# A mask row spread by TensorE, loads in parts, and key products of two heads side by side, in the opening of a cross-attention kernel

**Trace summary.** How to read it: one execution, slowest core, us unless ns; L and a number is a source line. 1 busy time by engine, 2 the same in 40 slices (tenths; PEclk the granted TensorE clock), 3 DMA queues, 4 the chain that set the end, 5 groups by cost and what they waited for, 6 DMA issues and landing times.

```text
span 220.5 us, 4207 instructions; the slowest of 8 cores (219.1 to 220.5 us)
## 1 busy us (share of the span) xinstructions
PE 208.5 (95%) x1621; PEld 169.8 (77%) x1621; DVE 126.5 (57%) x329; ACT 117.5 (53%) x264; POOL 30.8 (14%) x46
## 2 busy tenths in 40 slices
PE   7999899999999999999999999999999799999891
PEld 6997788879978978899997587567777557858491
DVE  0159986568659747323036918898971503265663
ACT  2157866777649956505443931067788233054643
POOL 3003930020000330076000005700000000000000
PEclk9999999999999999999999999999999999999997
DMA  5983399990000000011434442598000000000000
GB/s 77 295 218 66 115 345 348 319 349 11 0 3 0 0 0 3 0 46 32 71 61 68 67 71 43 197 305 267 4 3 0 4 0 0 4 0 0 0 3 19
DMA packets 9238, 18.82 MB, mean 85 GB/s; under 512 B 1946, under 2 KB 6530, under 8 KB 8706
## 3 DMA queue, kind: packets, MB, share of 16 engines
q1 hardware_dynamic: 9218, 18.55, 30.0%
HBM read 16.22 MB, written 0.10 MB: 74 GB/s over the span
## 4 chain that ended last, share of the span: by engine, by line
PE 76%; DVE 14%; ACT 6%; issue 2%; POOL 0%; DVEq 0%; ACTq 0%; POOLq 0%
PE ps L539 11%; PE ps L514 7%; PE ps L523 7%; PE ps L445 6%; PE ps L792 5%; PE ps L806 5%; PE ps L862 4%; DVE wide L1336 3%; DVE negmin L1469 3%; PE ps L475 3%; PE ps L758 3%; PE ps L879 3%; PE ps L943 2%; PE ps L922 2%; PE ps L623 2%
## 5 line engine op out<-in xcount | busy, mean ns | idle before, releaser
L539 PE MATMUL ps<-pt,split 128*128 128x384 f32 (+5 forms) x144 | 35.8, 362 | 0.8 <-DVE pt L1357 0.8
L1080 ACT ACTIVATE pt<-ps 128x384 fp32r<-128x384 f32 (+5 forms) x48 | 23.6, 502 | 19.5 <-PE ps L523 19.4
L1357 DVE TENSOR_TENSOR pt<-ps,pt 128x384 fp32r<-128x384 f32 (+5 forms) x48 | 27.1, 569 | 11.7 <-ACT pt L1080 11.4
L514 PE MATMUL ps<-split,qr 128*128 128x512 f32 (+3 forms) x117 | 31.5, 398 | 0.2 <-DVE negmin L1336 0.2
L1188 ACT ACTIVATE wide<-ps 128x400 f32<-128x400 f32 (+1 forms) x48 | 20.8, 504 | 14.4 <-PE ps L792 14.4
L1336 DVE CUSTOM_DVE_ANT_0 wide<-ps,bias 128x512 f32<-128x512 f32 (+3 forms) x39 | 24.7, 653 | 5.3 <-PE ps L514 5.2
L539 PEld LDWEIGHTS ps<-pt,split 128*128 128x128 f32 (+1 forms) x144 | 23.9, 189 | 4.6 <-DVE pt L1357 2.4
L523 PE MATMUL ps<-ident,wide 128*128 128x128 f32 (+1 forms) x156 | 25.0, 273 | 0.6 <-ACT wide L1073 0.6
L1469 DVE TENSOR_REDUCE negmin<-ps 128x1 f32<-128x512 f32 (+1 forms) x39 | 23.3, 648 | 2.9 <-PE ps L758 2.4
L523 PEld LDWEIGHTS ps<-ident,wide 128*128 128x128 f32 (+1 forms) x156 | 19.3, 137 | 5.3 <-issue 1.4
L514 PEld LDWEIGHTS ps<-split,qr 128*128 128x128 f32 (+1 forms) x117 | 19.8, 185 | 3.1 <-issue 0.6
(11 more groups left out here) (234 smaller groups left out, 327.9 us busy)
## 6 DMA issues: line engine op xcount, KB each, us to landing
early<-in_gu SPq DMA_DIRECT2D x4, 688.0 KB, 9.0
early<-in_w SPq DMA_DIRECT2D x2, 1024.0 KB, 14.4
wqkv<-in_qkv SPq DMA_DIRECT2D x2, 768.0 KB, 16.0
split<-bias SPq DMA_DIRECT2D x32, 45.1 KB
early<-in_down SPq DMA_DIRECT2D x2, 640.0 KB, 11.5
early<-in_wq SPq DMA_DIRECT2D x1, 1024.0 KB, 8.3
early<-in_wo SPq DMA_DIRECT2D x1, 1024.0 KB, 12.5
wgate<-in_wgate SPq DMA_DIRECT2D x2, 512.0 KB, 9.7
```

The source lines that it names most:

```text
L514: last = pe.matmul(dst, w[:, col:col + m], v[:, k0:k1], start=i == 0, stop=i == 2)
L539: last = pe.matmul(ps[:, 6, 0:w], lh[0:kr, c, :], rh[0:kr, tt % RING, 0:w], start=c == 0 and i == 0, stop=c == CHUNKS - 1 and i == 2)
L1080: act.activation(pthi[0:kr, tt % RING, 0:w], ps[0:kr, 3 + tt % RING, 0:w], ACT.Copy).then_inc(a["pt_hi"], 1)
L1357: dve.tensor_tensor(ptlo[0:kr, tt % RING, 0:w], ps[0:kr, 3 + tt % RING, 0:w], pthi[0:kr, tt % RING, 0:w].bitcast(FP32), ALU.subtract).then ...
```

**Old kernel.**

- Time, 3 runs: 222.15 us median (222.03 to 224.12)
- Profiled execution: 222.28 us, span 220.5 us on the slowest core
- PE, DVE, ACT, POOL busy: 95%, 57%, 53%, 14% of the span
- q's matmuls L445: start, busy: 10.01 us, 3.79 us
- products with the key weights L497: start, busy: 13.64 us, 2.90 us
- first scores L514, first mask step L1336: 16.24 us, 17.38 us
- GpSimd subtraction, 128x512 (L1628): 1.29 us
- first transposes of exponentials L523: 27.41 us

**Task.**

```
qn  = layernorm(x, ln_q_g, ln_q_b)
q   = (qn @ Wq) * 64**-0.5                 # 100 x 1024
k,v = split(context @ Wkv)                 # 1444 x 1024 each
sim = einsum('bhid,bhjd->bhij', q, k)      # 16 heads x 100 x 1444
sim = where(mask[:, None, None, :], sim, -inf)
out = softmax(sim) @ v ; x = x + tanh(attn_gate) * (out @ Wo)
```

**Patch.** The mask comes as one row on one partition instead of on 128; GpSimd turns it into fp32r, three matmuls over one row spread it over the partitions in PSUM, and ScalarE makes the bias from there, before q. wq comes in two halves of its columns and ctxT in its three pieces, each with its own semaphore. The constant matmuls ahead of q go from 9 to 3, then the mask's three, then 4. ScalarE evicts the first half of q and VectorE the second, whole, not in block form; a product with the key weights takes one head over 64 rows, two heads on the two halves of the rows (16 matmuls of 100 columns instead of 8 of 200). GpSimd, which no longer zeroes the block form, makes the low part of the context's last piece. Several later loads share a semaphore.

```diff
-EARLY = (3, 2, 9)
+EARLY = (3, 2, 3, 4)
...
+        QK_AT = [(0, 0), (4, 0), (6, 0), (6, 2 * S)]
+        QK_SENT = [4, 8, 16, 16]
+
+        def q0_views(xq):
+            b, c0 = QK_AT[xq]
+            hi, lo = (w[:, 4 * S * xq:4 * S * (xq + 1)].rearrange("p (i odd t) -> p odd i t", i=2, odd=2) for w in (qhi, qlo))
+            return hi, lo, ps[:, b:b + 2, c0:c0 + 2 * S].rearrange("p odd (i t) -> p odd i t", i=2)
...
-            ld(wq, ins["wq"], "wq")
+            ld(mask_u8, ins["mask"].partition_broadcast(1), "mask")
+            for n in range(2):
+                cols = slice(n * F0 // 2, (n + 1) * F0 // 2)
+                ld(wq[:, :, cols], ins["wq"][:, :, cols], f"wq{n}")
             ld(wk0, ins["wk0"], "wk0")
-            ld(rawT[:, :], ins["ctxT"], "ctxT")
-            ld(mask_u8, ins["mask"].partition_broadcast(P), "mask")
-            ld(ident[:, :], ins["ident"], "mask")
+            for j, (k0, k1) in enumerate(PIECES):
+                ld(rawT[:, k0:k1], ins["ctxT"][:, k0:k1], f"ctxT{j}")
+            ld(ident[:, :], ins["ident"], "ctx")
...
             start_clock(EARLY[2])
+            pe.wait_ge(mask_row_ok, 2)
+            for j, (k0, k1) in enumerate(PIECES):
+                pe.matmul(ps[:, 4 + j, 0:k1 - k0], ones_row, mask_row[:, k0:k1], start=True, stop=True)\
+                  .then_inc(mask_mm, 1)
+            start_clock(EARLY[3])
             pe.wait_ge(norm_ok, 2)
-            pe.wait_ge(load["wq"], 16)
             for m in range(M0):
+                if m % 4 == 0:
+                    pe.wait_ge(load[f"wq{m // 4}"], 16)
...
             pe.wait_ge(load["wk0"], 16)
+            pe.wait_ge(A0["bias"], NP)
             for xq in range(QP):
-                if xq % 2 == 0:
-                    pe.wait_ge(ev["q0"], xq // 2 + 1)
-                    pe.wait_ge(q0_odd, xq // 2 + 1)
+                if xq == 0:
+                    pe.wait_ge(ev["q0"], 1)
+                elif xq == 2:
+                    pe.wait_ge(q0_right, 1)
                 for i in range(2):
-                    m = 2 * xq + i
-                    last = pe.matmul(ps[:, 4 + xq, 2 * i * S:2 * (i + 1) * S], wk0[:, m, :], qbd[:, m, :, :],
-                                     start=True, stop=True)
-                last.then_inc(A0["q_mm"], 1)
+                    m, (b, c0) = 2 * xq + i, QK_AT[xq]
+                    for odd in range(2):
+                        r = slice(DH0 * odd, DH0 * (odd + 1))
+                        pe.matmul(ps[:, b + odd, c0 + i * S:c0 + (i + 1) * S], wk0[r, m, :], qh[r, m, :],
+                                  start=True, stop=True).then_inc(A0["q_mm"], 1)
...
-            for half in range(2):
-                act.wait_ge(mm["q0"], half + 1)
-                act.activation(qbd[0:DH0, 4 * half:4 * half + 4, 0, :],
-                               ps[0:DH0, 2 + half, 0:4 * S].rearrange("p (m t) -> p m t", m=4), ACT.Copy, scale=DH0 ** -0.5)\
-                   .then_inc(ev["q0"], 1)
+            for j, (k0, k1) in enumerate(PIECES):
+                act.wait_ge(mask_mm, j + 1)
+                act.activation(bias[:, k0:k1], ps[:, 4 + j, 0:k1 - k0], ACT.Identity, bias=negbig[:, 0:1], scale=BIG)\
+                   .then_inc(a["bias"], 1)
...
-            act.wait_ge(load["ctxT"], 16)
+            q0_out()
+            q0_hi(0)
             t0_hi(0)
-            q0_hi(0)
             t0_hi(1)
             t0_hi(2)
 
-            act.wait_ge(load["mask"], 32)
-            for k0, k1 in PIECES:
-                act.activation(bias[:, k0:k1], mask_u8[:, k0:k1], ACT.Identity, bias=negbig[:, 0:1], scale=BIG)\
-                   .then_inc(a["bias"], 1)
             for xq in range(1, QP):
                 q0_hi(xq)
...
+            q0_lo(0)
             t0_lo(0)
-            q0_lo(0)
             t0_lo(1)
-            t0_lo(2)
...
-            pool.memset(qbd, 0.0).then_inc(consts, 1)
-            pool.wait_ge(consts, 3)
+            pool.tensor_copy(ones_row, ones[0:1, :]).then_inc(mask_row_ok, 1)
+            pool.wait_ge(load["mask"], 16)
+            pool.tensor_copy(mask_row, mask_u8).then_inc(mask_row_ok, 1)
             a = A0
-            pool.wait_ge(load["ctx"], 32)
+            k0, k1 = PIECES[NP - 1]
+            pool.wait_ge(a["t_hi"], NP)
+            pool.tensor_tensor(tlo[:, k0:k1], rawT[:, k0:k1], thi[:, k0:k1].bitcast(FP32), ALU.subtract).then_inc(t_lo_end, 1)
+            pool.wait_ge(load["ctx"], 48)
```

More of the change, by code:

```diff
@@ L165, in build_layers @@
         khi, klo = bias[:, :].bitcast(FP32R), early[:, 0:SK].bitcast(FP32R)
-        qbd = outT[:, :].rearrange("p (m i t) -> p m i t", m=M0, i=2)
+        qh = outT[:, 0:M0 * S].rearrange("p (m t) -> p m t", m=M0)
         qhi, qlo = qr[:, 0, :], qr[:, 1, :]
@@ L173, in build_layers @@
         unused = big8[:, :, :].rearrange("p m t -> p (m t)")[:, 0:3 * D].rearrange("p (n d) -> p n d", n=3)
-        mask_u8 = wide[:, 6, 0:SK // 4].bitcast(U8)
+        mask_u8 = wide[0:1, 6, 0:SK // 4].bitcast(U8)
+        mask_row, ones_row = thi[0:1, :], tlo[0:1, 0:P]
         wq = early[:, 0:2048].rearrange("p (c n) -> p c n", c=C)
@@ L241, in build_layers @@
         load = {n: sem(f"load_{n}") for n in [
-            "x", "consts", "pos", "ctxT", "wq", "wk0", "gates", "mask", "ctx", "wv0", "wo", "w12", "qkv", "rot", "d1", "l1att", "kst0", "kst1", "kst2", "kst3",
+            "x", "consts", "pos", "ctxT0", "ctxT1", "ctxT2", "wq0", "wq1", "wk0", "mask", "ctx", "wv0", "mid", "rot", "d1", "l1att", "kst0", "kst1", "kst2", "kst3",
             "mem", "gu", "down"]}
-        consts = sem("consts")
+        consts, t_lo_end = sem("consts"), sem("t_lo_end")
+        mask_row_ok, mask_mm = sem("mask_row_ok"), sem("mask_mm")
         mean_mm, centred, squared, var_mm = sem("mean_mm"), sem("centred"), sem("squared"), sem("var_mm")
@@ L247, in build_layers @@
         var_ln, tok_ok, gfold = sem("var_ln"), sem("tok_ok"), sem("gfold")
-        gates_ok, q0_odd, pos_ok, cossin_mm, cossin_ok, vm_ok = (
-            sem(n) for n in ("gates_ok", "q0_odd", "pos_ok", "cossin_mm", "cossin_ok", "vm_ok"))
+        gates_ok, q0_right, pos_ok, cossin_mm, cossin_ok, vm_ok = (
+            sem(n) for n in ("gates_ok", "q0_right", "pos_ok", "cossin_mm", "cossin_ok", "vm_ok"))
         DENSE = ["q0", "o0", "f1", "f2", "qk", "rt", "vt", "d1", "cq", "cd", "gu", "dn",
@@ L354, in _ @@
             ld(hmask4[:, :], ins["hmask4"], "pos")
-            ld(tgate[:, :], ins["gates"].partition_broadcast(P), "gates")
+            ld(tgate[:, :], ins["gates"].partition_broadcast(P), "wv0")
             ld(wv0, ins["wv0"], "wv0")
-            ld(wo, ins["wo"], "wo")
-            ld(w1, ins["w1"], "w12")
-            ld(w2, ins["w2"], "w12")
+            ld(wo, ins["wo"], "mid")
+            ld(w1, ins["w1"], "mid")
+            ld(w2, ins["w2"], "mid")
             for e in range(2):
-                ld(wqkv[:, e, :, :], ins["qkv"][e], "qkv")
+                ld(wqkv[:, e, :, :], ins["qkv"][e], "mid")
             for e in range(2):
@@ L508, in s0_piece @@
                     pe.wait_ge(a["q_lo"], min(QP, (col + m - 1) // (4 * S) + 1))
-                if n < NP:
+                if n < NP - 1:
                     pe.wait_ge(a["t_lo"], n + 1)
+                elif n == NP - 1:
+                    pe.wait_ge(t_lo_end, 1)
                 wait(pe, a["s_neg"], n - NP + 1)
@@ L565, in _ @@
                     s0_piece(0, u, j)
-            pe.wait_ge(load["mask"], 32)
+            pe.wait_ge(load["ctx"], 48)
             for k in range(len(UNITS0)):
@@ L590, in _ @@
                     if k == len(UNITS0) - 1 and s == C0_STEP:
-                        pe.wait_ge(load["wv0"], 16)
+                        pe.wait_ge(load["wv0"], 32)
                         pe.wait_ge(a["o_ev"], k)
@@ L602, in o0_rows @@
                 return last
-            pe.wait_ge(load["wo"], 16)
+            pe.wait_ge(load["mid"], 16 * 5)
             pe.wait_ge(gfold, C + 1)
@@ L618, in _ @@
             last.then_inc(mean_mm, 1)
-            pe.wait_ge(load["w12"], 32)
+            pe.wait_ge(load["mid"], 16 * 5)
             for c in range(C):
@@ L641, in _ @@
             pe.wait_ge(xe_l, 1)
-            pe.wait_ge(load["qkv"], 32)
+            pe.wait_ge(load["mid"], 16 * 5)
             for m in range(4):
@@ L1041, in _, with q0_out @@
             a = A0
-            act.wait_ge(consts, 3)
-            for half in range(2):
-                act.wait_ge(mm["q0"], half + 1)
-                act.activation(qbd[0:DH0, 4 * half:4 * half + 4, 0, :],
-                               ps[0:DH0, 2 + half, 0:4 * S].rearrange("p (m t) -> p m t", m=4), ACT.Copy, scale=DH0 ** -0.5)\
-                   .then_inc(ev["q0"], 1)
+            for j, (k0, k1) in enumerate(PIECES):
+                act.wait_ge(mask_mm, j + 1)
+                act.activation(bias[:, k0:k1], ps[:, 4 + j, 0:k1 - k0], ACT.Identity, bias=negbig[:, 0:1], scale=BIG)\
+                   .then_inc(a["bias"], 1)
+            def q0_out():
```

(30 more changed lines are left out.)

**Outcome.** Slower: a run takes 0.88% more time than it did.

The changed kernel took 224.12 us (median of 10 runs, 223.89 to 224.98) against 222.03 us before: 1.0088 times the time, 95% interval 1.0065 to 1.0111. The forecast was 221.2 us.

The account below looks back on a forecast made before the run. The first 17 us were taken as bound by TensorE's queue, then a serial chain to VectorE's first mask step; 0.7 + 0.2 = 0.9 us saved turns 222.15 into 221.2 us, range 220.1 to 222.3.

Parts of the forecast that it names:

- TensorE's queue sets the start of q, not wq's landing: Opening, before q: TensorE's queue of constants and mask matmuls lets q begin near 10.4 us, 0.35 us later than before.
- The clock is fast by 10.5 us whatever stands ahead of q: Opening: the slow start lasts until about 10.5 us, so q, begun near 10.4 us, runs at the fast rate.
- q's matmuls at the fast rate take 2.7 us, so 0.7 us is gained: q's sixteen matmuls: 2.7 us at the fast rate instead of 3.80, so q ends near 13.1 us, 0.7 us earlier.
- From q's end to the first mask step 0.2 us is saved: Evictions and splits between q and VectorE's first mask step, 3.57 us before: work taken off ScalarE and VectorE saves about 0.2 us.
- The way to the other side: Before q: one-row matmuls or a gap delay the fast clock; q runs slow for 5.3 us, kernel about 223.9 us; chance 0.08.

**Why the prediction was wrong.**

The main cause is TensorE's clock. Three matmuls over one row (the mask spread over the partitions) stand among the constants whose purpose is to keep TensorE working ahead of q. On some cores the clock then rises from 1.2 to 2.4 GHz only at about 13 us, in the course of q; two of eight cores did so in the profiled execution, and by their spans about three in ten over the runs. The slowest core sets the time. There q took 4.66 us instead of 3.80 and ended at 15.59 us instead of 13.81, and the kernel ended 1.8 us later by the spans, 2.1 us by the clock of the runs. With the same three matmuls widened to 128 rows, 127 of them zeros, the changed kernel took 222.26 us instead of 224.12, 0.9992 times the kernel before. With three of nine constants made one-row in the kernel before, and nothing else changed, it took 1.0111 times as long, with all nine 1.0195 times.

On the late core q ends 2.17 us later than on a long core of the kernel with 128 rows (13.42 us). About 1.5 us of that are the clock: 1.11 us in q, 0.4 us in the constants, of which eight records ran slow instead of four. Some 0.6 us are time that the one-row matmuls take themselves at the slow rate: 0.29 us in the three (1.50 against 1.21 us), 0.3 us more until the first constant behind them is done. Why they take longer no run shows.

By the Trainium skill, "TensorE: Matmul & The Clock Gate", section "What's actually happening", the gate follows how busy TensorE has been recently, and its window runs freely and doesn't start anew with a kernel, so that the moment of the rise varies. The second half agrees: in one execution of the kernel before, the nine constants took 2.20 us on one core and 4.02 on another. The first half, read as plain busy time, doesn't: TensorE was busy in full in every window of core 1 from 6 to 16 us, and the clock still came late. The rows that a matmul uses matter here.

Point by point:

- **TensorE's queue sets the start of q, not wq's landing.** Right on the late cores: q started at 10.93 us on the slowest (forecast 10.4), although wq's first half had landed by 8.7 us. The queue was mis-sized: the seven constants took 1.33 + 2.00 = 3.33 us, not 3.0, and the mask's three 1.50, not 1.2, both for the one-row matmuls' own time. On the other six, whose clock was early, q began at 8.1 to 9.0 us, against 8.6 to 10.0 us on the eight cores before; that the time of the slowest core doesn't see.
- **The clock is fast by 10.5 us whatever stands ahead of q.** This step failed, and it decided the sign: on two cores the clock rose only at about 13 us, 2.5 us later than the forecast had it. The forecast took the moment of the rise, read in one core of the kernel before, as fixed in time. It depends on what TensorE does before it, and differs from core to core.
- **q's matmuls at the fast rate take 2.7 us, so 0.7 us is gained.** Wrong in size, and by itself it took the whole gain away. The 3.80 us of before was the fast rate already: with the change, a core whose clock was fast well before q took 3.71 us for it. The error is one of counting. A window counts every record that touches it, and q's matmuls overlap (each lasts 0.275 us), so that those that cross an edge count twice; the first window has none that reach in. The windows of q's 32 records alone, in the kernel before, core 5 (PE busy (x), PEld busy (x), PEclk, DMA share, GB/s):

```profile
10.00:11.00 1.00, 0.99 (x9) 1.00 (x10) 1.00 1.08 343
11.00:12.00 1.00, 1.00 (x12) 1.00 (x11) 1.00 0.97 279
12.00:13.00 1.00, 1.00 (x12) 1.00 (x11) 1.00 0.94 243
13.00:14.00 1.00, 0.80 (x8) 0.63 (x6) 1.00 1.00 184
```

The counts add up to 41 for 32 records. Nine, in the first window, is near the true fast rate (32 in 3.79 us, 8.4 a microsecond). The forecast took twelve for the fast rate and nine for a slow start.

- **From q's end to the first mask step 0.2 us is saved.** It became 19.27 - 15.59 = 3.68 us instead of 3.57. The 16 key products (of q with the key weights) over 64 rows took 2.03 us instead of 2.90, but only the first quarter (0.67 us) is waited for. Behind it the high part of the products (0.51), their low part (0.57) and the context's low part (0.65) stand one after another, and only then come the scores (0.95). The work taken from VectorE and ScalarE was in part not on this path, and in its place TensorE waited for VectorE. The waits of the slowest core, 9 to 24 us (us, times, longest; L538 the scores, L1340 the low part of the products, L1334 that of the context, L1358 the mask step):

```profile
PEld ps L538 <- DVE qr L1340: 0.8, 1, 0.8
DVE wide L1358 <- PE ps L538: 0.6, 1, 0.6
PE ps L538 <- DVE split L1334: 0.6, 1, 0.6
```

- **The way to the other side** named this mechanism, one-row matmuls that delay the fast clock, with 223.9 us against 224.12 measured. (A gap in TensorE's work, named beside them, there was none.) It got a chance of 0.08, too little: with eight cores the time needs only one late core. Its size was right by luck. q was to run slow throughout and to take 5.3 us for that, which has the counting error again: where q did run slow throughout, behind nine one-row matmuls, it took up to 7.00 us. It took 4.66 us because about two thirds of it ran fast.

What the rest of the change is worth shows with the mask's matmuls on 128 rows: nothing that 10 runs resolve (-0.08%, -0.4 to +0.24%). On its three long cores the first mask step came at 16.91 to 17.10 us against 17.38 and 17.42 on the long cores of the kernel before, and the spans at 220.1 against 220.4 to 220.5. That of its parts (halves of wq, pieces of the context, head pairs, GpSimd's subtraction) any one brings something alone wasn't tried.

The Trainium skill, same page, section "Part 3: Packing small matmuls — row/col tiling", has matmuls on different groups of rows run at the same time. The trace agrees in part: with two heads on 64 rows each the same products took 2.03 / 2.90 = 0.70 of the time, not half.

**What to carry to other kernels.**

Fillers and small side products ahead of dense work should use all 128 rows: a matmul over one row keeps TensorE busy in the profile and can still leave the clock low, and rows of zeros cost no time here (the three matmuls took 1.21 us on 128 rows and 1.50 us on one, both at the slow rate). On eight cores, look at every core's span and count the late ones over the runs: a stage that was late on three cores in ten was late in each of ten runs. Take a rate from the number of instructions and the time of the whole group, and compare it with a core that was surely fast; counts by window are too high where instructions reach over its edge.

**What was not expected of the hardware.**

- Rows of zeros count: with 127 of 128 rows of the moving data zero, the clock rose on every profiled core by about 9.3 us, within the range of full constants (5 to 10 us on the cores of the kernel before), and not at 13 us. The four constants behind the mask took 1.30 us on a core with a late rise, against 2.00 with one row.
- One-row matmuls can take a fast clock away: behind nine of them, in 2.30 us, and the granted clock fell to 0.50 at 8 to 9 us, though TensorE had been 97% busy from 7 to 8. With all nine constants over one row the kernel took 227.11 us against 222.21.
- The granted clock reads 1.00 in the opening although the matmuls run at the pace of 1.2 GHz: where all of q was slow it took 6.96 us with 1.00 shown throughout, and 6.98 us on a core on which the clock had fallen in the course of the kernel and 0.50 was shown for most of it.
